# Late statistics in another order, and high parts first where the convolution opens

## The edit

In the last triple, the column reduction goes ahead of a gain, a residual transfer goes behind a pair of weight differences on GpSimd, and the last two weight differences go behind its three additions. The early aggregation takes 20 chunks for 21, and the chunk left out (member 2 of the triple before) is counted between members 1 and 2 of the last triple. Where the convolution opens, GpSimd writes 8 rows of one input half and 3 of the other, ScalarE 14 rows of one half and VectorE 9 of the other; positions 0 and 1 run their products with high data before those with low data; ScalarE's rows of the second chunk come behind its copies of position 1's products, and VectorE's additions of these products come ahead of the transform of the second chunk. Two groups of filler products are shorter.

```diff
--- before.py
+++ after.py
@@ -77,6 +77,7 @@
 F16_BASE = 1024.0
 ROUND = 2.0 ** 23 + 0x6400
 SLOTS = 2 * MODS
+EARLY = RCH - MEMBERS - 1
 WSTEPS = TRIPLES * MEMBERS // (3 * HALVES)
 LOWEST = -3.0e38
 LOADS = 6
@@ -96,7 +97,7 @@
 XR = CR + 2
 VS = 3
 CPAIRS = CCH // 2
-ACT_ROWS = 6
+POOL_ROWS = (3, 8)
 COLS = 2
 PAIR_ROWS = ((0, 0), (0, 1), (0, 2), (0, 3), (0, 5), (1, 0), (1, 1), (1, 2), (1, 3), (1, 5))
 COL_AFTER = ((0, 1, 0), (0, 1, 1), (1, 0, 0), (1, 0, 1))
@@ -287,8 +288,8 @@
         mv = fb("mv", [P, HALVES, 2])
         gn_t = fb("gn_t", [P, 8, HALVES])
         about = fb("about", [P, 2, HALVES])
-        early = stats[:, :, RCH - MEMBERS - 1, 3:6]
-        early_n = float((RCH - MEMBERS) * RC)
+        early = stats[:, :, EARLY - 1, 3:6]
+        early_n = float(EARLY * RC)
         first_bias = fb("first_bias", [P, HALVES])
         pre = fb("pre", [P, 2, TR, HALVES * W])
         ext = fb("ext", [P, 2, LOADS])
@@ -543,12 +544,9 @@
                     if tables:
                         pool.wait_ge(s_field, 3 * i + j + 1)
                         table(i + 1, j)
-                    final = i == TRIPLES - 1 and j == MEMBERS - 1
-                    if before and final:
-                        residual(i - 1, j)
                     if units:
                         weights((MEMBERS * i + j) // WSTEPS, (MEMBERS * i + j) % WSTEPS)
-                    if before and not final:
+                    if before:
                         residual(i - 1, j)
                     if i == TRIPLES - 1 and j < 2:
                         first_rows(j, (2, 0)[j])
@@ -576,8 +574,6 @@
             for i in range(1, TRIPLES - 1):
                 triple(i)
             triple(TRIPLES - 1, tables=False)
-            weight_lo(NK - 1, 4)
-            weight_lo(NK - 1, 5)
             for j in range(MEMBERS):
                 pool.wait_ge(s_xlast[j], 16)
                 pool.wait_ge(s_gain, 3 * (TRIPLES - 1) + j + 1)
@@ -586,12 +582,20 @@
             pool.wait_ge(s_pre, 2)
             pool.wait_ge(s_pre_scaled, 1)
             pool.tensor_tensor(pre[:, 0], pre[:, 0], pre[:, 1], ALU.add).then_inc(s_pre, 1)
+            weight_lo(NK - 1, 4)
+            weight_lo(NK - 1, 5)
 
             pool.wait_ge(s_mT, RCH)
             pool.wait_ge(s_wlo, POS * NK)
             for col in (0, W + 1):
                 pool.memset(v_ring[:, :, :, :, :, col:col + 1].rearrange("p s l t k c -> p (s l t k) c").bitcast(F32), 0.0
                             ).then_inc(s_zero, 1)
+            pool.wait_ge(s_norm, 3)
+            for k in (1, 0):
+                first = XR - POOL_ROWS[k]
+                pool.tensor_scalar(xc[:, first:XR, k], value[:, k, (first - 1) * W:(XR - 1) * W].rearrange(
+                    "p (h w) -> p h w", w=W), rstd[:, 1, k:k + 1], nbias[:, 1, k:k + 1], ALU.mult, ALU.add
+                    ).then_inc(s_rest, 1)
             pool.wait_ge(s_m, 1)
             for col in (0, W + 1):
                 pool.memset(nest_rows[:, :, :, col:col + 1].rearrange("p k t c -> p (k t) c"), 0.0
@@ -796,9 +800,7 @@
                 for col in (1, 2):
                     act.activation(nest_weight(k, col, 0), taps[:, 3 - col], ACT.Copy).then_inc(s_tap_hi, 1)
 
-            rows(0, 1, XR - 1, (0,))
-            act.activation(xc[:, XR - ACT_ROWS:XR, 1], value[:, 1, (XR - 1 - ACT_ROWS) * W:(XR - 1) * W].rearrange(
-                "p (h w) -> p h w", w=W), ACT.Identity, bias=nbias[:, 1, 1:2], scale=rstd[:, 1, 1:2]).then_inc(s_rest, 1)
+            rows(0, 1, XR - 1 - POOL_ROWS[0], (0,))
             hi(1)
             for r in range(len(ITEMS)):
                 if r and ITEMS[r - 1][1] != COLS and ITEMS[r - 1][2] in (1, 3):
@@ -807,7 +809,9 @@
                     hi(r + 2)
                 if r in (4, 6):
                     nest_weights((r - 4) // 2)
-                if r + 3 < len(ITEMS) and ITEMS[r + 3][1:] in ((0, 5), (1, 5)):
+                if r == 2:
+                    next_rows(1)
+                elif 2 < r < len(ITEMS) - 3 and ITEMS[r + 3][1:] in ((0, 5), (1, 5)):
                     c = 2 * ITEMS[r + 3][0] + ITEMS[r + 3][1] + 1
                     if c < CCH:
                         next_rows(c)
@@ -1000,22 +1004,35 @@
             triple(TRIPLES - 1, last=True)
             for j in range(MEMBERS):
                 mask_transposes(TRIPLES - 1, j, last_rep[j], last_mask_ps[j], last=True)
-            keep_clock(6, spare_ps)
+            keep_clock(4, spare_ps)
             pe.wait_ge(s_agg, 1)
             about_sums(1, mv[:, :, 0])
-            keep_clock(7, spare_ps)
+            keep_clock(6, spare_ps)
             group_sums_about(2, 0, 2)
             keep_clock(4, spare_ps)
 
-            def first_position(k):
+            def first_position(k, vl, final=False):
                 for m in range(HALVES):
                     for n in range(3 * k, 3 * k + 3):
-                        for j, (wl, vl) in enumerate(((0, 0), (0, 1), (1, 0))):
+                        for wl in range(2 - vl):
                             last = pe.matmul(bank(0, m), u_w[:, n, 0, wl, m * P:(m + 1) * P],
                                              v_ring[:, 0, vl, :, n // 3, n % 3:n % 3 + W],
-                                             start=n == 0 and j == 0, stop=n == NK - 1 and j == 2)
-                    if k == HALVES - 1:
+                                             start=n == vl == wl == 0, stop=final and n == NK - 1)
+                    if final:
                         last.then_inc(s_m, 1)
+
+            def second_position():
+                for vl in range(2):
+                    if vl:
+                        pe.wait_ge(s_lo, 2)
+                    for m in range(HALVES):
+                        for n in range(NK):
+                            for wl in range(2 - vl):
+                                last = pe.matmul(bank(1, m), u_w[:, n, 1, wl, m * P:(m + 1) * P],
+                                                 v_ring[:, 1, vl, :, n // 3, n % 3:n % 3 + W],
+                                                 start=n == vl == wl == 0, stop=vl == 1 and n == NK - 1)
+                        if vl:
+                            last.then_inc(s_m, 1)
 
             def bank_free(r, m):
                 b = last_in_bank(r)
@@ -1056,11 +1073,17 @@
                     last.then_inc(s_m, 1)
 
             pe.wait_ge(s_wlo, POS * NK)
+            pe.wait_ge(s_first_hi, 1)
+            first_position(0, 0)
+            pe.wait_ge(s_hi, 1)
+            first_position(1, 0)
             pe.wait_ge(s_first_lo, 1)
-            first_position(0)
+            first_position(0, 1)
             pe.wait_ge(s_lo, 1)
-            first_position(1)
-            for r in range(1, len(ITEMS)):
+            first_position(1, 1, final=True)
+            pe.wait_ge(s_hi, 2)
+            second_position()
+            for r in range(2, len(ITEMS)):
                 pe.wait_ge(s_lo, r + 1)
                 if ITEMS[r][1] != COLS:
                     position(r)
@@ -1285,9 +1308,11 @@
                         power(i + 1 if final else i, 0 if final else j + 1)
                     if query:
                         query_max(i, j)
+                    if last and final:
+                        columns(i)
                     if before:
                         gain(i - 1, j)
-                    if query and final:
+                    if query and final and not last:
                         columns(i)
                     if before and final:
                         x1_stats(i - 1, 0)
@@ -1304,21 +1329,21 @@
             for j in range(MEMBERS):
                 gain(TRIPLES - 1, j, last_mask_ps[j])
             x1_stats(TRIPLES - 2, 1)
-            x1_stats(TRIPLES - 2, 2)
-
-            dve.wait_ge(s_stat2, 2 * (RCH - MEMBERS))
+            dve.wait_ge(s_stat2, 2 * EARLY)
             for a in range(HALVES):
-                ins = dve.bn_aggr(mv[:, a, :], stats[:, a, 0:RCH - MEMBERS].rearrange("p c s -> p (c s)"))
+                ins = dve.bn_aggr(mv[:, a, :], stats[:, a, 0:EARLY].rearrange("p c s -> p (c s)"))
             ins.then_inc(s_agg, 1)
             dve.wait_ge(s_agg, 1)
             mark(dve.memset(early[:, :, 0], early_n))
-            for j in range(MEMBERS):
-                x1_stats(TRIPLES - 1, j, last=True)
+            x1_stats(TRIPLES - 1, 0, last=True)
+            x1_stats(TRIPLES - 1, 1, last=True)
+            x1_stats(TRIPLES - 2, 2)
+            x1_stats(TRIPLES - 1, 2, last=True)
             dve.wait_ge(s_early, 2)
             dve.wait_ge(s_about, 2)
             dve.wait_ge(dve_step, steps[0])
             dve.wait_ge(s_stat2, 2 * RCH)
-            group_norm(1, 2, 0, 2, 2 * MEMBERS + 1, 2 * (RCH - MEMBERS) - 1)
+            group_norm(1, 2, 0, 2, 2 * (RCH - EARLY) + 1, 2 * EARLY - 1)
 
             turns, t_ops = [1], [0]
 
@@ -1362,7 +1387,7 @@
                 d = rows_of_chunk()
                 if c == 0 and p == 1 or c > 0 and p == 0:
                     dve.wait_ge(s_xc, 2 * c + 1)
```

(25 more changed lines are left out.)

## The computation

```python
# x: (1, 256, 96, 96) float32
# layer 0: a 1x1 convolution of the normalised x for the values, gained by a mask
q = floor(255 * (abs(g) - min) / ptp)          # g = group norm of x
FQ, FK = abs(ifft2(fft2(q) * high)), abs(ifft2(fft2(q) * low))
mask = softmax_max(Wq @ FQ + bq, Wk @ FK + bk) @ max_over_rows(Wq @ FQ + bq)
V = Wv @ group_norm(x) + bv
x = x + V + V * mask
# layer 1: group norm with 32 groups, then a 3x3 convolution, 256 to 256 channels
x = x + conv3x3(group_norm(x), weight_matrix, padding=1)
```

## Baseline

| what | value |
|---|---|
| median of 3 runs | 461.09 us (461.08 to 461.09) |
| profiled execution, its own time | 461.06 us |
| its span in the trace | 459.1 us |
| TensorE matmul busy | 421.4 us (92%) |
| VectorE busy | 400.5 us (87%) |
| ScalarE busy | 226.3 us (49%) |
| GpSimd busy | 126.9 us (28%) |
| convolution's first product (L1014) | at 230.51 us |

### Profiler output for the unedited kernel

How to read it: one execution, slowest core, us unless ns; L and a number is a source line. 1 busy time by engine, 2 the same in 40 slices (tenths; PEclk the granted TensorE clock), 3 DMA queues, 4 the chain that set the end, 5 groups by cost and what they waited for, 6 DMA issues and landing times.

```text
span 459.1 us, 6243 instructions
## 1 busy us (share of the span) xinstructions
PE 421.4 (92%) x2190; PEld 356.9 (78%) x2190; DVE 400.5 (87%) x661; ACT 226.3 (49%) x320; POOL 126.9 (28%) x160
## 2 busy tenths in 40 slices
PE   0389999998999999996889999999999999999996
PEld 0244444775787777775688989999999999999996
DVE  5889997982579999998886999999998998999785
ACT  1455777965788888886145125403312521422210
POOL 1126200003469988989601152000000000000000
PEclk9999999999999999998999999999999999999999
DMA  8970300125248888978101010000060000060016
GB/s 332 413 294 0 79 1 0 36 72 151 54 77 170 173 145 162 173 147 187 29 1 34 1 34 1 1 1 2 0 274 2 0 1 1 0 263 13 1 51 223
DMA packets 16543, 41.35 MB, mean 90 GB/s; under 512 B 2435, under 2 KB 11014, under 8 KB 15878
## 3 DMA queue, kind: packets, MB, share of 16 engines
q0 software_dynamic: 8400, 15.34, 17.6%
q1 hardware_dynamic: 8118, 25.68, 14.7%
HBM read 31.58 MB, written 9.44 MB: 89 GB/s over the span
## 4 chain that ended last, share of the span: by engine, by line
PE 57%; DVE 15%; ACT 12%; issue 5%; DMA 5%; POOL 3%; SPq 1%; DVEq 1%; ACTq 0%; POOLq 0%
PE psum L1041 34%; PE psum L881 9%; PE psum L1052 5%; DVE scratch L1244 3%; DMA xn<-x 3%; ACT scratch L685 2%; PE psum L858 2%; ACT value L626 2%; ACT psum L676 2%; DVE value L1406 2%; PE psum L846 2%; PE psum L866 2%; ACT scratch L679 2%; PE psum L962 2%; DMA value<-x 1%
## 5 line engine op out<-in xcount | busy, mean ns | idle before, releaser
L1041 PE MATMUL psum<-v_ring,u_w 128*128 128x384 f32 x1044 | 190.3, 342 | 2.7 <-DVE v_ring L1401 1.6
L1041 PEld LDWEIGHTS psum<-v_ring,u_w 128*128 128x128 f32 x1044 | 187.5, 188 | 4.1 <-DVE v_ring L1401 2.7
L781 ACT ACTIVATE v_ring<-v_buf 128x768 fp32r<-128x768 f32 x41 | 34.7, 847 | 102.4 <-PE psum L1041 48.6
L962 PE MATMUL psum<-wq_sb,scratch 128*128 128x256 f32 x288 | 72.8, 383 | 0.4 <-ACT scratch L685 0.4
L962 PEld LDWEIGHTS psum<-wq_sb,scratch 128*128 128x128 f32 x288 | 49.4, 190 | 12.9 <-DVE class_max L1253 1.4
L881 PE MATMUL psum<-xn,scratch 128*128 128x512 f32 x104 | 47.1, 613 | 1.5 <-DVE scratch L1103 1.5
L1401 DVE TENSOR_TENSOR v_ring<-v_buf,v_ring 128x768 fp32r<-128x768 f32 x41 | 40.1, 979 | 2.8 <-ACT v_ring L781 2.8
L881 PEld LDWEIGHTS psum<-xn,scratch 128*128 128x128 f32 x104 | 20.2, 197 | 26.5 <-issue 24.5
L1162 DVE TENSOR_REDUCE ext<-scratch 128x1 f32<-128x1536 f32 x24 | 40.1, 1746 | 0.0
L1244 DVE TENSOR_TENSOR scratch<-scratch,psum 128x768 f32<-128x768 f32 x24 | 22.8, 950 | 17.4 <-ACT scratch L679 12.8
L482 POOL DMA_DIRECT2D table_ring<-inverse x24 | 20.3, 847 | 63.8 <-PE psum L951 63.5
(11 more groups left out here) (156 smaller groups left out, 658.0 us busy)
## 6 DMA issues: line engine op xcount, KB each, us to landing
xn<-x SPq DMA_DIRECT2D x12, 768.0 KB, 12.0
value<-x POOLq DMA_DIRECT2D x21, 384.0 KB, 5.5
table_ring<-inverse POOLq DMA_DIRECT2D x24, 288.0 KB, 5.4
out<-value SPq DMA_DIRECT2D x2, 3072.0 KB, 9.2
region_w<-wconv SPq DMA_DIRECT2D x6, 384.0 KB, 3.3
region_w<-forward SPq DMA_DIRECT2D x1, 1728.0 KB, 19.7
out<-value SPq DMA_DIRECT2D x1, 1536.0 KB, 5.2
scratch<-x SPq DMA_DIRECT2D x3, 384.0 KB, 4.8
```

What stands on the lines that cost most here:

```text
L781: act.activation(split_part(r, 0), transformed(r), ACT.Copy).then_inc(s_hi, 1)
L962: pe.matmul(query_ps[:, d], fq[:, j, a, d * P:(d + 1) * P], wq_sb[:, a, :], start=a == 0, stop=False)
L1041: last = pe.matmul(bank(r, m), u_w[:, n, p, wl, m * P:(m + 1) * P], v_ring[:, r % VS, vl, :, n // 3, n % 3:n % 3 + W], start=n == 0 and j ...
```

## Expected

VectorE was taken to set the pace ahead of the convolution, TensorE behind its start; 1.8 (statistics and opening) + 1.1 + 1.1 (two pauses) = 4.0 us saved, giving 457.1 us, between 455.9 and 459.5.

## On the chip

Change in run time: -0.81%.

The changed kernel takes 457.13 us (median of 6 runs, 457.04 to 457.75) against 461.08 us of the kernel before beside it: a ratio of 0.9919, with a 95% interval of 0.9908 to 0.9929. The profiled execution took 457.04 us, and its span is 455.0 us, 4.1 us shorter.

The account below looks back on a forecast made before the run.

Parts of the forecast that it names:

- the term for the statistics: Group norm's statistics ahead of the convolution: a late transfer held them up; its chunk counted next to last saves 0.6 us.
- the term for the opening: Convolution's positions 0 and 1: earlier TensorE start and VectorE transform, no 0.51 us pause; 1.8 us together with the statistics.
- the two pauses: TensorE's pauses at 252.07 (1.12 us) and 274.97 (1.07 us) vanish once ScalarE copies position 1 first; 1.1 us each.
- the lead reaches the end: Steady part of the convolution: TensorE and VectorE shift together, so the whole 4.0 us should reach the end.
- mere help: Last triple: the column reduction moving ahead of a gain helps the same statistics chain; no size of its own given.
- Position 0 ending 1.3 us sooner: TensorE's first convolution position: starts 1.3 us earlier by its own schedule and ends some 1.3 us sooner.
- VectorE 4.4 us earlier from the sums on: VectorE behind position 1: its 3.36 us wait for odd_b vanishes, leaving it about 4.4 us earlier from there.
- The feared slowdown: GpSimd opens the convolution 3 us late, its rows hold VectorE's first transform 2 more: about 462.5 us; chance of slower 0.03.

## Afterwards

### Why the predicted time was right, and where its steps were not

The prediction was 457.1 us and the kernel takes 457.13. That the two agree this closely is luck: of the 4.0 us predicted, the term for the statistics was about 0.5 us too small and the term for the opening about 0.7 us too large.

**Main cause.** ScalarE's copies of position 1's odd products out of PSUM, now ahead of the second chunk's rows, bring the largest part. Before, VectorE's sums waited 3.36 us for `odd_b`, which these copies write, and TensorE paused 1.12 us behind the sums and 1.07 us a little later. With this order put back alone the kernel took 459.55 us, and with this order alone changed in the old kernel it took 458.99 for 460.93 us. From the norm's last operation (`nbias`, on VectorE) to the products behind TensorE's last pause it is 46.11 us before, 43.75 with the order alone and 43.26 with the whole change. So the order brings 2.36 of the 4.04 us by which TensorE passes that pause earlier. The prediction had 2.2 for it, as the two pauses, and the size held. The way there is VectorE's: with the order alone its sums start 3.47 us earlier, counted from `nbias`, and its run from there to the last pause is 1.11 us longer.

**The measured parts.** 0.10 us was there before the changed part began (the last reduction of class maxima at 212.44 for 212.54 us); the statistics gave 1.19 - 0.10 = 1.09 us; the copies 2.36; the opening 0.49, which is what the other parts leave. They sum to the 4.04 us. Behind that both kernels run the same with TensorE never waiting, so the lead reaches the end, as was said.

**Statistics: 0.6 predicted, 1.09 measured.** The prediction took a transfer that lands at 220.52 us for the one thing that holds up the statistics. The chain of waits names it, but VectorE had only just come free. Its rows before the change:

```profile
216.83 2.69 DVE L1270 SCALAR_TENSOR_TENSOR value<-psum,value 128x768 f32<-128x768 f32 x3 [1.06 <-PE psum L972]
219.43 2.13 DVE L1278 BATCH_NORM_STATS2 stats<-value 128x6 f32<-128x384 f32 x4
221.59 1.31 DVE L1311 BATCH_NORM_AGGREGATE mv<-stats 128x2 f32<-128x126 f32 x2
```

The statistics ran from 219.43 to 221.56 without a gap. There were two gates at the same moment. The other was VectorE itself, idle 1.06 us ahead of the last gains while the mask products waited for the column reduction. From the last reduction of class maxima to the final aggregation it was 13.39 us before and 12.25 after, 1.14 less. With the reduction behind the gain again, the wait returned (1.05 us) and it was 13.12, so the rest of the change brings 0.27 us without it. With the transfer put back and the reduction left early, VectorE waited 0.79 us for the transfer and it was 13.34, so the early reduction brings 0.05 us without the later transfer. Neither pays much without the other, and the reduction's place, named as mere help, was as needed as the transfer's.

**Opening: 1.2 us predicted beside the statistics, 0.49 measured.** This is the step that failed most. The prediction had TensorE start position 0 1.3 us earlier against the norm, and VectorE's first transform 1.2 us earlier, and let this carry on to the end. Counted from `nbias`, TensorE started 0.51 us earlier (1.14 for 1.65) and 0.60 at full clock, since ScalarE's 1.31 us are two operations and half of them ends only about 0.8 us ahead of the old start. VectorE's transform started 0.51 us earlier (3.61 for 4.12), and it is VectorE that counts: its unbroken run from the sums to the low part of the next chunk's second position sets when TensorE passes the last pause. With three more filler products ahead of the group sums, TensorE's position 0 took 6.72 for 7.40 us at a clock of 1.00, it then waited 0.90 us for VectorE, and the time was 457.29 us. In the changed kernel, in this one, and in those with the column reduction or the transfer put back, it is 43.25 or 43.26 us from `nbias` to the end of the last pause, whether position 0 took 7.40 or 6.72 to 6.74 us. With the opening put back the kernel took 457.41 us, where 458.3 would have followed from the prediction, and VectorE's low part ended 0.46 us later than in the changed kernel, near the 0.49. The medians, 457.41 and 457.13, are closer than the runs of either kernel spread, so that this small part rests on the traces.

**Position 0 ending 1.3 us sooner by the opening, 1.9 with the predicted 0.6 of the statistics.** It began 1.70 us sooner and ended 1.0 sooner, as it took 7.40 for 6.71 us. The stretch of the changed kernel behind its start (window, us, TensorE busy, granted clock, DMA share, GB/s):

```profile
228.70:230.00 1.30, 1.30 (x5) 0.50 0.06 13
```

The granted clock was 0.50 from 228.7 to 230 us, half of 2.4 GHz, after TensorE had stood idle for 1.54 us ahead of the group sums. The prediction had no term for the clock. It cost nothing in the end, for the reason just given.

**VectorE 4.4 us earlier from the sums on.** The sums began 5.17 us earlier (245.27 for 250.44), but the run to the last pause took 25.66 us instead of 24.53. The additions now meet GpSimd's work on the weight taps: eight additions took 5.38 us from first start to the next operation instead of 3.75, 1.63 more. Before, this work met a transform step instead, which took 1.49 us and now takes 0.95, 0.54 less. What was left is the 4.04 us.

**The feared slowdown** did not come: GpSimd wrote its last zeros at 225.72 us, 1.9 us before the norm was ready, and VectorE did not wait for GpSimd's rows. Its two delays of 3 and 2 us would give about 466 us on top of the 461.1 before, or 462.1 on top of the 457.1 predicted; 462.5 is neither.

### What to carry to other kernels

Find the engine that arrives last at the last pause ahead of the saturated part, and count a gain only as far as it moves that engine; a faster opening of the other one turns into a longer wait. Where a chain of waits names a transfer, look at what the waiting engine was doing until then: if it came free in the same moment there are two gates, and both have to move. A producer's copy that frees two engines belongs ahead of work that is needed only microseconds later.

### What the runs showed of the hardware

VectorE is slowed by GpSimd only in some operations. In the changed kernel, with GpSimd's three operations on the taps running from 249.24 us:

```profile
248.00 1.02 DVE L1431 SCALAR_TENSOR_TENSOR value<-sum_b,value 128x384 f32<-128x384 f32 x2
248.94 1.57 DVE L1431 SCALAR_TENSOR_TENSOR value<-odd_b,value 128x384 f32<-128x384 f32 x2
249.24 2.87 POOL L608 TENSOR_TENSOR taps<-taps 128x256 f32<-128x256 f32 x3 [13.34 <-DMA taps<-wconv]
250.43 2.09 DVE L1431 SCALAR_TENSOR_TENSOR value<-sum_b,value 128x384 f32<-128x384 f32 x2
252.44 1.02 DVE L1431 SCALAR_TENSOR_TENSOR value<-odd_b,value 128x384 f32<-128x384 f32 x2
```

Two additions take 1.02 us by themselves and up to 2.09 us beside GpSimd. Before the change the same GpSimd work met the sums and differences, which have one operand in PSUM, and these stayed at 1.02 and 1.01 us; a transform step behind them, with its inputs in SBUF, took 1.49 instead of 0.95 us:

```profile
251.01 2.95 POOL L604 TENSOR_TENSOR taps<-taps 128x256 f32<-128x256 f32 x3 [15.16 <-DMA taps<-wconv]
251.37 1.01 DVE L1425 TENSOR_TENSOR odd_b<-psum,odd_b 128x384 f32<-128x384 f32 x2
...
253.28 1.49 DVE L1343 SCALAR_TENSOR_TENSOR t_buf<-xc 128x768 f32<-128x768 f32 x1
```

GpSimd is slowed too: before, its first two operations took 0.73 us each beside the sums and differences, and the third 1.34 us beside a low part, which itself took 1.06 us; in the changed kernel all three took 0.85 to 0.93 us. The Trainium skill, "SBUF — State Buffer", section "Who interferes with whom", says that a VectorE instruction with two inputs in SBUF contends with a GpSimd instruction that reads SBUF, and that one with at most one SBUF input, outside the 2-port perf modes, does not; these rows agree.

The clock of TensorE varied between executions of nearly the same program. After the same 1.54 us of idle time ahead of the group sums the granted clock fell to 0.50 in the profiled executions of the changed kernel and of the one with the old opening (position 0 in 7.40 and 8.94 us), and stayed at 1.00 in those with the old copies' order and with the old place of the reduction (6.72 and 6.74 us). What decides between the two is not shown. The Trainium skill, "TensorE: Matmul & The Clock Gate", section "What's actually happening", says that "the default state is throttled, and activity releases the throttle"; the half clock of these two executions, behind an idle stretch, agrees. Fillers run at the low clock too, and can then hold up the small products behind them: with the transfer put back, six of them took 5.47 us for 2.84 at a clock of 0.50, and VectorE waited 2.12 us for the group sums behind them.
